# A graph attention layer on 8 cores: weighed attention vectors by float products, degrees from a second load of the adjacency, biases off TensorE

## The diff under test

- The vectors of head 0 are made from an attention vector that a DMA broadcasts to all partitions (`weigh_first`). Their two columns are put ahead of the head's 256 columns in `Wp`, so that `project_first` makes f1 and the values in one matmul of 258 columns. It takes four banks.
- The vectors of heads 1 to 3 come from float32 matmuls of two columns each, on weights that the host turned (`weigh`). VectorE's twelve sums of products for these heads go, and so do TensorE's `spread_attention_vectors`.
- GpSimd makes both halves of the heads' weights; ScalarE made the high ones.
- The row sums of the adjacency (`degrees`) leave ScalarE's first stage and are made later, from a second load of the adjacency.
- The two biases that matmuls added are added by GpSimd in SBUF (`add_output_bias`, `add_message_bias`).
- The first layernorm of graph 0 goes in two halves, and VectorE makes its variance and shift.
- Values of a head have four places in place of two, and `project(0, 2, ...)` comes before the first attention.
- The idle matmuls change: 19 to 46 before the first row, 22 to 8 ahead of the first attention, 27 to 16 ahead of and within the first feed-forward.
- The last result is made and stored by tile, not by half, and the host lays x, the adjacency and the weights out by partition, so that a partition's data is contiguous.
- The order of many instructions of the four engines is changed.

```diff
-            sp.dma_start(avec_f, a_heads.rearrange("h (j o) -> (h j) o", j=2)).then_inc(ld_avec, 16)
...
+            sp.dma_start(aout[:, :], a_heads[0].partition_broadcast(P)).then_inc(ld_first, 16)
...
+                if h == 1:
+                    sp.dma_start(acol[:, :, :, :], a_columns).then_inc(ld_acol, 16)
+                    sp.dma_start(turned_heads[:, :, :, :], W_heads_turned).then_inc(ld_turned_heads, 16)
...
+            sp.dma_start(turned_w[0].bitcast(I32), adj[0]).then_inc(ld_again[0], 16)
+            sp.wait_ge(deg_made, 1)
...
             for b in range(NB):
-                for half in range(2):
-                    sp.wait_ge(result_made, 2 * b + half + 1)
-                    for t in (2 * half, 2 * half + 1):
-                        sp.dma_start(out[b, cols(t), :], xres[b][:, t, :]).then_inc(result_stored, 16)
+                for t in range(NT):
+                    sp.wait_ge(result_made, results(b, t))
+                    sp.dma_start(out[b, cols(t), :], xres[b][:, t, :]).then_inc(result_stored, 16)
...
+            def weigh(h):
+
+                pe.wait_ge(ld_acol, 16)
+                pe.wait_ge(ld_turned_heads, 16)
+                to = weighed("wa") if h > 1 else bank("wa", 0, wa_set, 2)[:, 0:KC * 2 * H].rearrange("p (k s) -> p k s", k=KC)
+                for k in range(KC):
+                    for c in range(2):
+                        last = mm(to[:, k, 2 * h:2 * h + 2], turned_heads[:, h - 1, c, cols(k)], acol[:, h, c, :],
+                                  start=(h, k, c) == (1, 0, 0), stop=(h, k, c) == (H - 1, KC - 1, 1), skip_group_check=True)
+                last.then_inc(wa_psum, 1)
...
-            def first_column(half):
+            def project_first(half):
+
                 pe.wait_ge(hT_lo, KC)
-                to = bank("firstcol", half, first_col_copied, half + 1)
+                pe.wait_ge(wp_lo, 1)
                 for tt in range(2):
+                    to = bank("proj0", 2 * half + tt, values_lo_made, half + 1)
                     for k in range(KC):
-                        last = split3(to[:, cols(tt, 2)], cut(hT, ALL, k, cols(2 * half + tt)), cut(Wa_first, ALL, k),
-                                      k == 0 and tt == 0, k == KC - 1)
-                last.then_inc(first_col_psum, 1)
+                        last = split3(to[:, 0:2 + O], cut(hT, ALL, k, cols(2 * half + tt)), cut(Wp, ALL, k, slice(0, 2 + O)),
+                                      k == 0, k == KC - 1)
+                last.then_inc(values_psum, 1)
...
-                mm(to[:, :], pick[:, 0:1].broadcast_to([P, P]), bias[:, 0:2, :].rearrange("p s o -> p (s o)"), start=False, stop=True,
-                   skip_group_check=True).then_inc(down_psum, 1)
...
-                mm(to[:, 0:O], pick[:, 0:1].broadcast_to([P, P]), bias[:, 2, :], start=False, stop=True, skip_group_check=True).then_inc(lin_psum, 1)
...
-            spread_attention_vectors(0)
-            spread_attention_vectors(1)
-            idle_first(9)
-            idle_first(10)
+            idle_first(8)
+            idle_first(8)
+            idle_nodes(0, 6)
+            idle_nodes(1, 8)
             make_hT(0)
-            spread_attention_vectors(2)
-            spread_attention_vectors(3)
+            idle_scales(4)
+            idle_scales(4)
+            idle_first(4)
+            idle_first(4)
             first_row()
-            first_column(0)
-            project(0, 0, 0)
-            first_column(1)
-            project(0, 0, 1)
+            project_first(0)
+            project_first(1)
+            weigh(1)
             project(0, 1, 0)
+            weigh(2)
+            weigh(3)
             project(0, 1, 1)
             feature_rows(0)
-            idle_attention(5)
+            project(0, 2, 0)
             transposes(0, 0)
-            idle_attention(6)
+            spread(1)
+            idle_attention(4)
+            project(0, 2, 1)
             transposes(0, 1)
-            idle_attention(7)
-            spread(1)
+            idle_attention(4)
             feature_columns(0)
-            idle_attention(4)
             attention(0, 0)
...
-            idle_output(14)
-            idle_output(13)
+            idle_output(4)
+            idle_output(4)
+            idle_output(4)
             ffn_up(0, 0)
+            idle_output(4)
             ffn_up(0, 1)
...
             def degrees(half):
 
-                act.wait_ge(ld_adj[half], 16)
-                for t in (2 * half, 2 * half + 1):
-                    last = nc.scalar.activation(M[t // 2][:, cols(t % 2, 2), :].rearrange("p t o -> p (t o)"),
-                                                pp[1][:, t, :].bitcast(I32), ACT.Copy, accum_out=deg[:, t:t + 1])
+                act.wait_ge(ld_again[half], 16)
+                for t in range(NT // 2):
+                    words = turned_w[half][:, t, :]
+                    last = nc.scalar.activation(words, words.bitcast(I32), ACT.Copy, accum_out=deg[:, 2 * half + t:2 * half + t + 1])
...
-            lo_hT(0, 0)
-            lo_hT(0, 1)
-            weigh(1)
             masked(0, 0)
             masked(0, 1)
             rows_with_edges(0)
-            weigh(2)
+            split_own_wa()
+            values_lo(0, 0, 0)
             maximum(0, 0)
-            weigh(3)
+            values_lo(0, 0, 1)
...
+            def weights(h):
+                pool.wait_ge(ld_head[h], 16)
+                ts(Wp[0][:, :, head_cols(h)], heads_w(h), 1.0, 1.0, ALU.mult, ALU.mult).then_inc(wp_hi, 1)
                 pool.wait_ge(wp_hi, h + 1)
-                tt(Wp[1][:, :, cols(h, O)], heads_w(h), f32(Wp[0][:, :, cols(h, O)]), ALU.subtract).then_inc(wp_lo, 1)
+                tt(Wp[1][:, :, head_cols(h)], heads_w(h), f32(Wp[0][:, :, head_cols(h)]), ALU.subtract).then_inc(wp_lo, 1)
...
+            def add_message_bias(b, half):
+
+                pool.wait_ge(bias_scaled, 1)
+                pool.wait_ge(new_x_normalised, 2 * b + half + 1)
+                for t in (2 * half, 2 * half + 1):
+                    last = tt(xres[b][:, t, :], degree_bias[:, t, :], xres[b][:, t, :], ALU.add)
+                last.then_inc(own_bias, 1)
```

More of the change, by code:

```diff
@@ L54, in bank_of @@
         return 0
-    if step == "row" and n == 0:
+    if step == "row0" or step == "row" and n == 0:
         return 4
[L57 to L60, removed]
+    if step == "row" and n == 1:
+        return 7
+    if step == "wa":
+        return 7
+    if step == "proj0":
+        return FIRST_VALUE_BANKS[n]
+    if step == "proj" and n in VALUE_BANKS:
+        return VALUE_BANKS[n]
     if step == "featrow":
-        return (3, 6, 3)[n]
+        return (7, 3)[n]
     if step in LATE_BANKS:
@@ L129, in gnn_kernel @@
         pT = pair("pT", [P, NT, N])
-        Wh = pair("Wh", [P, 2, NT, O])
+        Wh = [pair(f"Wh{k}", [P, NT, O]) for k in range(2)]
         yb = sb("yb", [P, KC, N])
@@ L235, in gnn_kernel, with weighed @@
         msg_w = xa[:, :, :].rearrange("p (k s) o -> p k (s o)", k=KC)
[L236 to L240, removed]
+        pick_f = flat(q)[:, O:O + 2 * H]
+        degree_bias = turned_heads[:, 0:2, :, :].rearrange("p h c f -> p (h c) f")
+        products = flat(pT[0]).rearrange("p (s o) -> p s o", o=O)
+        def weighed(step):
+            return psum(step)[:, 0:KC * 2 * H].rearrange("p (k s) -> p k s", k=KC)
         xs = xa, xb
@@ L284, in proj, with head_cols, first_values, projected @@
         def proj(b, h, half):
-            return 2 + half if (b, h) == (0, 1) else half
+            return 2 * head_count(b, h) + half
         def head_count(b, h):
             return H * b + h
+        def head_cols(h):
+            return slice(2 + h * O, 2 + (h + 1) * O)
+        def first_values(half):
+            k = bank_of("proj0", 2 * half)
+            return banks[:, k:k + 2, 0:2 + O]
+        def projected(b, h, half):
+            if (b, h) == (0, 0):
+                return first_values(half)[:, :, 2:]
+            return psum("proj", proj(b, h, half)).rearrange("p (t o) -> p t o", t=2)
+        def values(b, h):
+            return (Wh[0], Wh[1], M, WM)[VALUE_SLOT[b][h]]
         block = ctx.enter_context(nc.Block())
@@ new lines, in _ @@
+            sp.wait_ge(hT_psum, KC)
+            sp.wait_ge(first_wa_made, 2 * KC)
+            sp.wait_ge(wp_lo, H)
+            for k in range(2):
+                sp.dma_start(turned_w[k].bitcast(I32), adj_turned[k])\
+                    .then_inc(ld_turned[k], 16)
+            for dst, src in ((aout[:, :], a_out), (gamma[:, :], ln_gamma), (beta[:, :], ln_beta), (bmsg[:, :], b_msg)):
+                sp.dma_start(dst, src.partition_broadcast(dst.shape[0])).then_inc(ld_const, 16)
+            for dst, src in ((b1col, b1), (b2col, b2)):
+                sp.dma_start(dst[:, :], src).then_inc(ld_const, 16)
@@ L363, in selector, with idle_nodes, idle_scales @@
                 return pick[:, s:s + 1].broadcast_to([P, P])
[L365 to L373, removed]
+            def weigh(h):
```

(126 more changed lines are left out.)

574 lines of the change are left out of this document (285 added, 289 removed).

## The computation

```python
def gat_heads(x, adj, W, a):                       # x [B,N,F], W [H,F,O], a [H,2O]
    Wh = einsum('bnf,hfo->bhno', x, W)             # "values"
    f1 = einsum('bhno,ho->bhn', Wh, a[:, :O])
    f2 = einsum('bhno,ho->bhn', Wh, a[:, O:])
    e = f1[:, :, :, None] + f2[:, :, None, :]
    e = where(e > 0, e, 0.01 * e)
    e = where(adj > 0, e, -1e9)
    return einsum('bhnm,bhmo->bhno', softmax(e), Wh)

h = relu(layernorm(x))
h = elu(gat_heads(h, adj, W_heads, a_heads))       # 4 heads, concatenated
out = elu(gat_heads(h, adj, W_out, a_out))         # 1 head
y = relu(out @ w1 + b1) @ w2 + b2 + out
x = x + layernorm(y) * gamma + beta
h = relu(layernorm(x))
mi, mj = h @ Wi.T, h @ Wj.T
deg = adj.sum(axis=1)
x = x + deg[None, :, None] * (mi + b) + einsum('ij,bjo->bio', adj, mj)
```

## Where the time went without the edit

| | |
|---|---|
| time, median of 3 runs | 201.69 us (200.73 to 202.64) |
| span of the profiled execution, slowest core | 198.0 us (197.1 to 198.0 over the cores) |
| TensorE busy | 185.9 us, 94% |
| VectorE, ScalarE, GpSimd busy | 147.6, 136.2, 101.7 us |
| mean granted TensorE clock of core 0 | 0.998 |
| moved by DMA | 9.16 MB; 7160 of 8330 packets under 2 KB |

### Its profile

The page is one execution under the profiler, slowest core; times in us unless marked ns, Lnnn a source line. Parts: engine busy times, 40 slices in busy tenths (PEclk is TensorE's granted clock), DMA queues, the critical chain, the costliest instruction groups (busy, mean ns, idle before and its releaser), DMA issues.

```text
span 198.0 us, 3780 instructions; the slowest of 8 cores (197.1 to 198.0 us)
## 1 busy us (share of the span) xinstructions
PE 185.9 (94%) x1281; PEld 168.8 (85%) x1281; DVE 147.6 (75%) x396; ACT 136.2 (69%) x284; POOL 101.7 (51%) x143
## 2 busy tenths in 40 slices
PE   0999989989989999999999999999989999999992
PEld 0969778778989898989989989899979998899792
DVE  4789999699698386586987865577775986885543
ACT  3477979969979996997699879461798167323300
POOL 5534379952557976768785658210753641131000
PEclk9999999999999999999999999999999999999999
DMA  4899440300000030030000000300000000000033
GB/s 132 239 285 237 94 174 16 106 3 0 0 3 0 2 106 5 0 106 3 0 0 0 3 0 20 89 3 0 0 0 3 0 0 3 0 0 5 0 106 106
DMA packets 8330, 9.16 MB, mean 46 GB/s; under 512 B 748, under 2 KB 7160, under 8 KB 8312
## 3 DMA queue, kind: packets, MB, share of 16 engines
q1 hardware_dynamic: 8312, 8.93, 15.5%
HBM read 7.88 MB, written 1.05 MB: 45 GB/s over the span
## 4 chain that ended last, share of the span: by engine, by line
PE 66%; ACT 7%; DVE 6%; issue 3%; ACTq 0%
PE bank L358 18%; PE bank L360 18%; PE bank L359 18%; PE bank L479 7%; ACT p L817 3%; DVE p L1215 1%; ACT p L794 1%; PE bank L589 1%; DVE q L1177 1%; PE bank L579 1%; PE bank L488 1%; DVE Wh_lo L1238 1%; PE bank L457 1%; DVE q L1255 1%; ACT h_hi L742 1%
## 5 line engine op out<-in xcount | busy, mean ns | idle before, releaser
L1219 DVE TENSOR_TENSOR pT_lo<-bank,pT_hi 128x512 fp32r<-128x512 f32 x40 | 25.9, 684 | 14.7 <-ACT pT_hi L742 14.7
L817 ACT ACTIVATE p<-p,nm 128x512 f32<-128x512 f32 x40 | 28.5, 726 | 0.0
L1596 POOL TENSOR_SCALAR yb<-yb 128x512 f32<-128x512 f32 x20 | 12.8, 654 | 26.7 <-ACT yb L842 26.7
L1177 DVE CUSTOM_DVE_ANT_0 q<-mask,bank,some 128x512 f32<-128x512 bf16 x36 | 24.8, 743 | 1.6 <-issue 1.5
L358 PE MATMUL bank<-pT_hi,Wh_hi 128*128 128x512 f32 x64 | 25.5, 398 | 0.0
L360 PE MATMUL bank<-pT_hi,Wh_lo 128*128 128x512 f32 x64 | 25.0, 391 | 0.0
L359 PE MATMUL bank<-pT_lo,Wh_hi 128*128 128x512 f32 x64 | 25.0, 390 | 0.0
L742 ACT ACTIVATE pT_hi<-bank 128x512 fp32r<-128x512 f32 x40 | 21.7, 598 | 3.5 <-PE bank L479 3.0
L1601 POOL TENSOR_TENSOR h_lo<-yb,h_hi 128x512 fp32r<-128x512 f32 x14 | 18.0, 1304 | 11.2 <-ACT h_hi L742 11.2
L479 PE MATMUL bank<-ident,p 128*128 128x128 f32 x144 | 19.3, 274 | 0.6 <-DVE pT_lo L1219 0.6
L794 ACT ACTIVATE p<-q,f1col 128x512 f32<-128x512 f32 x28 | 18.3, 723 | 0.5 <-DVE g L1177 0.4
(11 more groups left out here) (217 smaller groups left out, 589.9 us busy)
## 6 DMA issues: line engine op xcount, KB each, us to landing
p<-adj SPq DMA_DIRECT2D x2, 512.0 KB, 7.4
xb<-x SPq DMA_DIRECT2D x2, 512.0 KB, 6.8
p<-L_gnn_W_out SPq DMA_DIRECT2D x1, 1024.0 KB, 13.8
xa<-x SPq DMA_DIRECT2D x2, 256.0 KB, 3.0
y<-L_gnn_W_heads SPq DMA_DIRECT2D x2, 256.0 KB, 7.1
yb<-L_gnn_W_heads SPq DMA_DIRECT2D x2, 256.0 KB, 9.6
xa<-adj_turned SPq DMA_DIRECT2D x1, 512.0 KB, 9.3
y<-adj_turned SPq DMA_DIRECT2D x1, 512.0 KB, 10.1
```

The lines of the kernel that those rows point to most:

```text
L817: nc.scalar.activation(p[:, t, :], p[:, t, :], ACT.Exp, bias=nm[:, n % 2, t:t + 1], accum_out=rsum[:, t:t + 1]).then_inc(unit_exp, 1)
L1177: nc.vector.tensor_tensor_reduce(out=q[:, t, :], in0=mask[:, t, :], in1=psum("row", n)[:, :], scale=some[:, t:t + 1] if n else 1.0, scalar ...
L1219: tt(pT[1][:, jt, :], psum(tr_step(n), jt)[:, :], f32(pT[0][:, jt, :]), ALU.subtract).then_inc(probs_lo, 1)
```

## Timing with the edit

Run time went up by 0.76%.

The changed kernel takes 203.59 us (median of 14 runs, 201.18 to 205.47) beside 201.65 us for the kernel before: ratio 1.0076, interval 1.0043 to 1.011. It is slower by three quarters of a per cent, where 195.7 us was forecast. Every ratio in this document compares the fast runs of two kernels alone, so it is not exactly the quotient of the medians over all runs. The profiled execution spans 201.8 us on its slowest core and 198.0 us on its fastest; before, the cores lay between 197.1 and 198.0 us.

The account below looks back on a forecast made before the run. The prediction took TensorE to bound the kernel: about 4.7 us less work on its list, 1 us at the start and 0.5 us at the end, about 6 us in sum, 201.7 to 195.7 us, range 192.5 to 199.0.

Parts of the forecast that it names:

- the halved layernorm starts earlier ... and I count 1 us in all: At the start: head 1's 1.4 us of products go and layernorm starts earlier, against 16 added idle matmuls; 1 us gained.
- The removed work: On TensorE: f1 columns 2.6 us, biases 1.9, spreads 0.5, idle matmuls 1.7 and 1.3; with 2.6 added, about 4.7 us less.
- the forecast's prices: On TensorE: a matmul of two columns 0.11 us, 256 columns 0.12, 512 about twice that, two-column float perhaps 0.22.
- The end: After the last transposes: the last result covers 256 columns, not 512, and one store less follows; 0.5 us gained.
- The idle matmuls ahead of the feed-forward: Ahead of the feed-forward: 11 fewer idle matmuls save 1.3 us, of which half may come back as waiting.
- The rival named: TensorE waits on later GpSimd and ScalarE deliveries, 1 us in each of eight units: 204 us; slower by over 1%, chance 0.05.

## Looking back

### Why the prediction was wrong

The prediction summed what leaves TensorE's list, added 1 us for an earlier start and 0.5 us for a shorter end, and came to 195.7 us. Measured were 203.59 us, against 201.65 us before.

**The main cause of the outcome: the vectors of head 0 come late, at a place where TensorE's list has nothing else to do.** TensorE's first row waits 2.4 us for them and starts at 13.71 us in place of 11.68. With a constant in place of the broadcast load, GpSimd's splits of the weights held back until VectorE had finished, and the idle matmuls ahead of the feed-forward put back, the kernel took 198.92 us, on a chip where the kernel before took 203.13 us: ratio 0.9817 in place of 1.0076, 5.2 us. Of the three edits the idle matmuls alone gave 0.3 us (ratio 1.006), within the uncertainty. Three things make the vectors late, of which the first two were tested by a run each:

- *The load.* A 256 KB broadcast of the attention vectors stands ahead of head 0's weights in the queue. With it left out alone, VectorE's products of the weights and the vectors start 2.3 us earlier (median of the cores), and the kernel takes 200.95 us, ratio 0.999.
- *VectorE held up by GpSimd.* The products read both operands from SBUF now, and GpSimd splits the same weights at the same moment. The first product took 0.82 and the second 1.38 us in place of 0.42, and two masks took 2.71 us on the slowest core, for 1.28 where no split ran beside them. With nothing but GpSimd's splits held back, all products took 0.42 us again, the masks 1.3 to 1.7 us, and the kernel took 201.18 us, ratio 1.0018. The Trainium skill, "SBUF — State Buffer", section "SBUF: two separate sides", states that VectorE, in its two-port modes or with two SBUF inputs, and GpSimd contend for a port pair that is locked for a whole instruction. The trace agrees: the first and second products end 0.3 us after the GpSimd instructions that they overlap, and before, with an operand in PSUM, the third and fourth took 0.42 us beside GpSimd's split (1.29 us from 8.36 us).
- *VectorE's own order.* Before, VectorE rounded the vectors right behind the products; now it makes a part of hT's low half in between, 0.6 us. No run changed this alone.

On the slowest core the load took 2.2 us, the stretched products 1.4 and the order 0.6; the vectors had had 1.8 us to spare (ready at 9.86 us, read at 11.68). That leaves 2.4 us, for the 2.0 us by which the first row starts later; the rounding itself took 0.3 us less than before.

**The step that failed: "the halved layernorm starts earlier ... and I count 1 us in all", taken off for the start.** Its part on the layernorm held: the normalisation of the nodes began at 6.58 us in place of 8.44. But the first row needs the vectors as well, and the prediction never asked when head 0's weights would arrive behind another 256 KB, nor what VectorE's products cost beside GpSimd. The term was -1 us; measured, TensorE's first row started 2.0 us later and VectorE's first masked row 2.4 us later (16.80 us for 14.41).

**TensorE's clock was not in the sum at all.** Before, it was 1.00 between 10 and 20, 30 and 50, and 140 and 160 us on every core. After, it is 0.66 to 0.83 in the first stretch on three cores, 0.91 or 0.92 in the second on three and 0.91 in the third on six. By the clock alone, at 0.91 a stretch of 20 us loses up to 1.8 us, and at 0.83 one of 10 us up to 1.7 us. Cores of the same execution show what it costs where it falls. From the start of the feed-forward to the last unit's transposes the changed kernel takes 3.88 us on the two cores with full clock and 4.92 to 4.97 us on the six without, 1.0 us. In the kernel with load, splits and idle matmuls mended, the stretch from the first row to the last unit's spread takes 126.2 us on the three cores with full clock between 30 and 50 us and 127.4 to 128.0 us on the other five, 1.2 to 1.8 us. Each fall is between its two levels, 2.4 and 1.2 GHz, and stands behind a wait: matmuls of 258 columns started 0.21 us apart at 16.2 us and 0.12 us apart from 17.5 us on. The Trainium skill, "TensorE: Matmul & The Clock Gate", Part 1, says that the clock is gated by how busy the engine has been; the trace agrees, as twelve more idle matmuls in the wait for the first row brought the clock there to 1.00 on all eight cores. As the falls hit some cores and not others, and the time is that of the slowest, they also spread the cores: 197.1 to 198.0 us became 198.0 to 201.8.

**The removed work was right.** On the slowest core, from the first row to the last unit's spread, the columns of head 0, the early idle matmuls and the float products should have given 1.7 us (-2.6 - 1.7 + 2.6). The stretch grew by 3.3 us (126.06 to 129.31): of the 5.0 us between, the lower clock from 10 to 20 us and from 30 to 50 us took up to 1.7 + 1.8 = 3.5 us by its rows, and TensorE's waits, 3.9 us in place of 2.1, took 1.8. That is 5.3 us, so nothing is left to lay on the forecast's prices. The float products cost 0.23 us each, for 0.22 forecast.

**The end was right.** Biases off TensorE, 1.9 us, and a last result of 256 columns, 0.5 us, were to give 2.4 us; from the last transposes to the end the kernel takes 46.7 us in place of 49.15, 2.4 us less.

**The idle matmuls ahead of the feed-forward were counted with the wrong sign.** The prediction took 1.3 us off for eleven fewer and let half come back. The feed-forward started 3.4 us after the first of them in place of 3.6, with a wait of 1.8 us in their place, and the clock then fell to 0.91 on six cores. Putting them back made the clock full on all eight and the feed-forward 1.1 us shorter on a core that had lost it (3.86 us for 4.93); the kernel took 202.58 us, ratio 1.006.

**The rival named was close in direction.** It had TensorE waiting in stretches that were full, because GpSimd gets more to do. The waits came in the first 50 us and ahead of the feed-forward, not 1 us in each of eight units, and from 60 to 80 us TensorE was as full as before, 20.00 us. So that its figure, 204 us, lies next to the measured 203.59 is luck. GpSimd's own lateness shows in one wait, 1.8 us ahead of the feed-forward; at the start it did its harm by holding VectorE up.

**What stays open:** between 30 and 50 us TensorE is 1.8 to 2.4 us less busy than before on every core even in the kernel with load, splits and idle matmuls mended. On its slowest core two waits for VectorE stand there, 1.5 us for `featrow` and 0.75 us for `pT_lo`, where the kernel before has one of 0.7 us, and on five cores the clock falls there. Making the third head's values late again shortens the first wait to 0.5 us, but the kernel then took 204.71 us, ratio 1.0184, so this is no way to get the time back. Which part of the new order causes these waits was not isolated, nor what each fall of the clock costs in the median of the slowest core. And 198.92 us at ratio 0.9817 is 3.7 us under the kernel before, not the 6 us of the forecast.

### What to carry to other kernels

Before counting what leaves the busiest engine's list, follow the chain that feeds its first real work, load by load, and note how much time it has to spare: here the vectors had 1.8 us, and bytes put ahead of that load, a second engine set on the same data and one more instruction in between took 4.2 us. Work in SBUF that moves onto GpSimd may not be free for VectorE; look at which of VectorE's instructions will run beside it, and let GpSimd wait if it has the time. Idle matmuls that seem to cost time may fill a wait that stays, and taking them out can cost the clock of the real work behind.

### What the runs showed that was not expected

- A small VectorE instruction suffers as a large one does: on the slowest core of the changed kernel the two-column `ge`, 0.16 us elsewhere, took 0.61 us beside GpSimd's split of head 2.
- Adding two waits to GpSimd's list brought the first row forward by 1.4 us (median of the cores).
- 256 KB less ahead of a load brought it forward by 2.3 us (median of the cores, 0.9 to 3.4), where 1.3 us were estimated from the mean rate of the first 10 us. Why it is more was not tested.
- The falls of the clock come singly to some cores: a wait for the first row of 1.35 to 2.9 us stood on all eight cores of the changed kernel, and the clock fell behind it on three, whose waits were 2.4 to 2.9 us; a fourth core waited 2.7 us and kept it.
